# The order of work within the phases of a four-layer kernel, arranged anew

## The edit

The tables of steps have other numbers; what is computed, the shapes and the engine of each operation stay. In X, `l1_q` goes from step 1 to 3 and `l1_k` from 4 to 5, exps of several heads go a step earlier, the first of the four sums goes from step 5 to 7 and the second from 13 to 11, the third and fourth from 16 and 17 to 17 and 18. The split of the maxima (`SPLIT_MAX`) goes from step 16 to 13, its transposition (`l0_maxT`) from 18 to 17, and `split_lo` of layer 1 from step 11 to 13. In Y, the first maxima go from step 3 to 2, the last from 19 to 20, and `l3_x` now stands ahead of `l3_hidden`. The banks of `ps_work` follow the new order.

Within a step VectorE takes the maxima first, then the split of the maxima, then the weighing, the results of `ps_work` and the splits; TensorE takes the scores first, then the sums, then the fills.

```diff
--- before.py
+++ after.py
@@ -64,33 +64,31 @@
 
 
 STEPS = 26
-FILLS = {"X": {"l0_out": 0, "l1_q": 1, "l1_k": 4, "priorT": 11, "countT": 14, "l0_v": 14, "l0_maxT": 18,
-               "l0_self_v": 25},
-         "Y": {"l0_fT": 0, "l0_xT": 0, "l0_q": 2, "l0_k": 4, "l1_unfold0": 7, "l1_unfold1": 8, "l1_attnT": 11,
-               "l0_unfold0": 11, "l1_out": 12, "l0_unfold1": 12, "l2_out": 14, "l0_attnT": 16,
-               "l3_hidden": 18, "l3_x": 19, "l1_v": 19, "l3_adapt": 21, "l1_maxT": 24, "l0_self_k": 25,
-               "l0_self_qT": 25}}
-
-TAKES = {"X": {"l0_out": 0, "l1_q": 2, "l1_k": 4, "priorT": 11, "countT": 14, "l0_v": 16, "l0_maxT": 18,
-               "l0_self_v": 25},
-         "Y": {"l0_fT": 1, "l0_xT": 1, "l0_q": 2, "l0_k": 4, "l1_unfold0": 7, "l1_unfold1": 8,
-               "l0_unfold0": 12, "l1_out": 12, "l0_unfold1": 12, "l1_attnT": 13, "l2_out": 14, "l0_attnT": 17,
-               "l3_hidden": 19, "l3_x": 19, "l1_v": 19, "l3_adapt": 21, "l1_maxT": 24, "l0_self_k": 25,
-               "l0_self_qT": 25}}
-
-MAX_STEPS = {"X": (0, 1, 1, 1, 3, 4, 5, 5, 6, 7, 8, 8, 8, 10, 13, 13),
-             "Y": (3, 3, 4, 6, 6, 7, 7, 9, 10, 10, 12, 14, 15, 16, 18, 19)}
-EXP_STEPS = {"X": (0, 0, 1, 1, 2, 3, 3, 5, 5, 6, 7, 7, 7, 8, 9, 9),
+FILLS = {"X": {"l0_out": 0, "l1_q": 3, "countT": 19, "l1_k": 5, "priorT": 12, "l0_maxT": 17, "l0_self_v": 23,
+               "l0_v": 14},
+         "Y": {"l0_fT": 0, "l0_xT": 0, "l0_q": 2, "l0_k": 4, "l1_unfold1": 8, "l1_unfold0": 6, "l1_out": 12,
+               "l1_attnT": 11, "l0_unfold0": 11, "l0_unfold1": 14, "l2_out": 14, "l0_attnT": 15, "l3_hidden": 20,
+               "l3_x": 19, "l1_v": 20, "l1_maxT": 25, "l0_self_k": 25, "l3_adapt": 21, "l0_self_qT": 25}}
+
+TAKES = {"X": {"l0_out": 0, "l1_q": 4, "l1_k": 5, "priorT": 12, "countT": 19, "l0_v": 17, "l0_maxT": 18,
+               "l0_self_v": 23},
+         "Y": {"l0_fT": 1, "l0_xT": 2, "l0_q": 3, "l0_k": 4, "l1_unfold0": 8, "l1_unfold1": 8, "l0_unfold0": 12,
+               "l1_out": 12, "l0_unfold1": 14, "l1_attnT": 13, "l2_out": 14, "l0_attnT": 15, "l3_hidden": 21,
+               "l3_x": 19, "l1_v": 22, "l3_adapt": 21, "l1_maxT": 25, "l0_self_k": 25, "l0_self_qT": 25}}
+
+MAX_STEPS = {"X": (0, 1, 1, 1, 4, 4, 5, 6, 7, 8, 8, 8, 8, 11, 13, 13),
+             "Y": (2, 3, 4, 5, 6, 6, 7, 9, 10, 11, 12, 14, 15, 16, 18, 20)}
+EXP_STEPS = {"X": (0, 0, 1, 1, 2, 2, 3, 5, 5, 6, 6, 6, 7, 7, 8, 8),
              "Y": (0, 0, 2, 2, 3, 3, 4, 4, 5, 5, 6, 6, 7, 7, 9, 9)}
 
-SUM_STEPS = {"X": (5, 13, 16, 17), "Y": (3, 5, 8, 11)}
-COPY_STEPS = {"X": (13, 21), "Y": (6, 13)}
-
-SPLIT_MAX = {"X": 16, "Y": 20}
-SPLITS = {"X": (5, 7, 8, 11), "Y": (6, 6, 9, 12)}
-
-STEP_OF = {"dense_w": 6, "key_w": 9, "x_bo": 14, "max_bias": 18, "self_wv": 22, "self_w": 23,
-               "layer_norm": 24, "ln_end": 25}
+SUM_STEPS = {"X": (7, 11, 17, 18), "Y": (3, 5, 8, 10)}
+COPY_STEPS = {"X": (16, 23), "Y": (5, 11)}
+
+SPLIT_MAX = {"X": 13, "Y": 20}
+SPLITS = {"X": (6, 7, 9, 13), "Y": (6, 6, 9, 12)}
+
+STEP_OF = {"dense_w": 8, "key_w": 9, "x_bo": 14, "max_bias": 21, "self_wv": 22, "self_w": 23, "layer_norm": 24,
+           "ln_end": 25}
 WEIGH_LAG = 3
 
 DVE_HEADS = (0, 1, 2, 3, 7, 11)
```

## What the kernel has to compute

```python
x = x + _L0_cond_ref(x, fside_BxSxS_0, itok_B_18_1004, L0_cond_Wq, ...)          # 16 heads, softmax over 256 keys + self
x = x + _L1_cond_ref(x, mask_SxS_bk0, itok_Sx32_0_1023, mask_Sx32_bk1, ...)      # 16 heads, sparse or dense
x = x + _L2_cond_ref(x, itok_B_0_63, L2_cond_W, L2_cond_b)                       # x @ W[cat] + b[cat]
x = x + _L3_cond_ref(x, itok_B_0_8, L3_cond_W1, ..., L3_cond_beta)               # relu adapter, layer norm
```

## Baseline

| | before |
|---|---|
| median of 3 runs (lowest to highest) | 635.87 us (631.03 to 639.63) |
| profiled execution | 634.76 us, span 633.0 us |
| PE busy | 494.5 us (78%) |
| VectorE (DVE) busy | 462.1 us (73%) |
| ScalarE (ACT) busy | 265.7 us (42%) |
| GpSimd (POOL) busy | 214.6 us (34%) |
| mean granted TensorE clock | 0.918 |
| ACT exps waiting for PE scores (L792) | 98.5 us |
| DVE layer 1 maxima waiting for PE scores (L949) | 84.6 us |
| POOL weighing waiting for ACT exps (L1203) | 75.2 us |

### One profiled run, no edit

The page is one execution under the profiler, slowest core; times in us unless marked ns, Lnnn a source line. Parts: engine busy times, 40 slices in busy tenths (PEclk is TensorE's granted clock), DMA queues, the critical chain, the costliest instruction groups (busy, mean ns, idle before and its releaser), DMA issues. The chain is left out here.

```text
span 633.0 us, 11013 instructions
## 1 busy us (share of the span) xinstructions
PE 494.5 (78%) x3320; PEld 324.1 (51%) x3342; DVE 462.1 (73%) x1166; ACT 265.7 (42%) x490; POOL 214.6 (34%) x168
## 2 busy tenths in 40 slices
PE   4548686878798878997898779987988787848674
PEld 4415364555466545673566456654665445515242
DVE  5999277668669883989398947895698759459733
ACT  1204513815481447335553646264724462531430
POOL 9701200116623471428132833265223702000102
PEclk9858778988999999989999999899999989888787
DMA  5310313042303240314130522033022300230100
GB/s 173 100 35 2 92 42 103 2 125 61 104 10 94 84 115 2 100 36 138 28 100 18 122 62 76 26 100 101 25 76 67 102 2 3 67 100 1 50 20 17
DMA packets 48720, 40.80 MB, mean 64 GB/s; under 512 B 9395, under 2 KB 48692, under 8 KB 48692
## 3 DMA queue, kind: packets, MB, share of 16 engines
q1 hardware_dynamic: 47876, 40.06, 22.8%
q10 hardware_dynamic: 816, 0.39, 0.2%
HBM read 12.72 MB, written 2.10 MB: 23 GB/s over the span
## 5 line engine op out<-in xcount | busy, mean ns | idle before, releaser
L792 ACT ACTIVATE weights<-ps_exp 128x512 f32<-128x512 f32 x256 | 143.1, 600 | 103.7 <-PE ps_exp L556 98.5
L949 DVE CUSTOM_DVE_ANT_0 ps_max<-ps_max,max_bias 128x256 f32<-128x256 f32 x256 | 100.6, 457 | 84.7 <-PE ps_max L544 84.6
L1203 POOL TENSOR_TENSOR weights<-weights,key_w 128x512 f32<-128x512 f32 x60 | 102.2, 1734 | 75.2 <-ACT weights L792 75.2
L556 PE MATMUL ps_exp<-q_stack,k_stack 100*128 100x256 bf16 x512 | 98.7, 284 | 28.1 <-DMA q_stack<-maxT 19.9
L544 PE MATMUL ps_max<-k_stack,q_stack 97*128 97x256 bf16 x512 | 99.7, 291 | 25.2 <-DVE rowmax L942 11.7
L576 PE MATMUL ps_sum<-weights,vals 128*32 128x256 f32 x1024 | 70.0, 392 | 30.0 <-DVE weights L980 20.8
L942 DVE TENSOR_REDUCE rowmax<-ps_max 128x2 f32<-128x512 f32 x128 | 82.4, 683 | 14.0 <-PE ps_max L544 14.0
L544 PEld LDWEIGHTS ps_max<-k_stack,q_stack 97*128 97x128 bf16 x512 | 46.1, 101 | 60.4 <-DVE rowmax L942 23.9
L556 PEld LDWEIGHTS ps_exp<-q_stack,k_stack 100*128 100x128 bf16 x512 | 47.3, 101 | 54.8 <-issue 17.1
L980 DVE TENSOR_TENSOR weights<-weights,key_w 128x512 f32<-128x512 f32 x68 | 66.6, 1012 | 4.8 <-ACT weights L792 4.8
L576 PEld LDWEIGHTS ps_sum<-weights,vals 128*32 128x32 f32 x1024 | 28.1, 110 | 58.6 <-issue 22.9
(11 more groups left out here) (138 smaller groups left out, 784.5 us busy)
## 6 DMA issues: line engine op xcount, KB each, us to landing
q_stack<-parts SPq DMA_DIRECT2D x96, 128.0 KB, 2.4
k_stack<-parts SPq DMA_DIRECT2D x96, 128.0 KB, 2.4
f_in<-in_fside_BxSxS SPq DMA_DIRECT2D x8, 256.0 KB, 4.1
x_in<-in_x SPq DMA_DIRECT2D x8, 256.0 KB, 4.3
wc<-in_L_cond_W SPq DMA_DIRECT2D x8, 256.0 KB, 2.7
out<-x SPq DMA_DIRECT2D x8, 256.0 KB, 2.2
w<-in_w_all SPq DMA_DIRECT2D x2, 512.0 KB, 4.9
w<-in_w_all SPq DMA_DIRECT2D x1, 1024.0 KB, 7.6
```

The source lines that it names most:

```text
L556: last = mm(dst[:, k * S:(k + 1) * S], k_stack[layer][0:ROWS_EXP, at, k * P:(k + 1) * P], q_stack[layer][0:ROWS_EXP, at, :], start=not lay ...
L792: op(weights[:, e % RING, :], ps_exp[:, e % 2, :], ACT.Exp).then_inc(exp_done, 1)
L949: last = v.tensor_tensor_reduce(scores, scores, max_bias[:, k, :], 1.0, MAX_START, ALU.add, ALU.max, rowmax[1][:, k, slot(e):slot(e) + 1])
L1203: g.tensor_tensor(wt, wt, key_w[:], ALU.mult).then_inc(weighted_pool, 1)
```

## A guess before measuring

The prediction took TensorE to bound Y and VectorE to bound X, so only waits could go. It summed 2.0 + 0.7 - 0.5 = 2.2 us a turn, 15 us over some seven turns: 635.9 - 15 = 621 us, range 606 to 636.

## Measured

Faster: a run takes 6.3% less time than it did.

The kernel with the new order took 596.06 us (median of 4 executions, 593.03 to 597.35) against 636.29 us before (4 executions, 631.03 to 639.63): a ratio of 0.937 with a 95% interval of 0.929 to 0.944, 40 us less. The profiled execution has a span of 593.5 us where it was 633.0.

The account below looks back on a forecast made before the run.

Parts of the forecast that it names:

- Y is bound by TensorE, X by VectorE: Per turn of the middle: TensorE is busy 27.4 of Y's 28.5 us, VectorE 31.4 of X's 34.0.
- At the hand-over from X to Y, 2.0 us a turn: End of X: low split behind the maxima's split, transposition not behind the fourth sum; Y's first exps some 2 us earlier.
- The part about the fourth sum: End of X: the transposition no longer waits behind the fourth sum, itself waiting for GpSimd's last head; within the 2.0 us.
- GpSimd's chain starts earlier, so that the fourth sum needn't take the gain back: In X: two exps ahead of l1_q start GpSimd's ten heads earlier, protecting the hand-over's gain; no size of its own.
- l3_x ahead of l3_hidden spares VectorE 0.7 us of GpSimd's additions: In Y: the earlier l3_x copy makes GpSimd's additions overlap less with VectorE's split of the maxima; 0.7 us gained.
- The ends of the run keep their time: Ends of the run, with no second layer to overlap: their time should not change.
- A loss of 0.5 us a turn from the later l1_q, l1_k and low split: Layer 1's stack complete about 2 us later, l1_q and l1_k later: 0.5 us taken back.
- a rival 1 us more than is saved: Later l1_q, l1_k, low split: VectorE waits in X, TensorE at Y's start; 643 us, no chance of its own given.

## Afterwards

### Why the prediction missed

The main cause of the measured 40 us is that phase X got shorter, 28.2 us over its six full occurrences, and the largest part of that, 15.4 us, came from the order at its beginning. In X, TensorE scores heads, ScalarE takes the exp, and GpSimd and VectorE weigh them; before, TensorE put a 1.9 us projection of l1_q ahead of the exp of GpSimd's first head and then stood still for 2.2 us in front of the first sum. With the projection alone moved behind those exps the kernel took 617.9 us (ratio 0.979), with the first sum alone moved two steps later 625.6 us (0.986), with the whole early order 615.4 us (0.967). Summed over the six X phases, the early part alone gives 15.4 us and the end of X alone (split of the maxima, transposition, low split) 9.3. About 3 of the 28.2 us belong to TensorE's granted clock, which fell to its lower level inside five of these X phases before and inside two after. In X phases where it stayed at 1.00 the length went from 32.0 us to 29.6 with the early part alone, to 30.8 with the end of X alone, not at all with the order of Y alone, and to 27.9 with everything.

The prediction was 621 us, 15 us less, in a range of 606 to 636. It had the direction right, and 596 lies outside the range. The clock doesn't explain this: two executions at 0.927 before and 0.928 after took 628.75 and 595.28 us, still 33.5 us apart. Its steps:

- **Y is bound by TensorE, X by VectorE.** That Y gave little fits it: the seven Y phases gave 6.5 us, the X phases 28.2. For X it was read too simply. VectorE's 31.4 us of busy time held time in which it was blocked by GpSimd; over the whole run its busy time fell by 26.4 us with not one instruction less.
- **At the hand-over from X to Y, 2.0 us a turn, because the low split no longer stands ahead of the last maxima and the transposition is ahead of the fourth sum.** With this part alone the kernel took 622.8 us, and X was 1.5 us shorter (9.3 us over six), or 1.2 at a clock of 1.00. The mechanism is there and was sized too large: alone, the earlier split of the maxima runs into GpSimd's last head, and its first two operations take 1.09 and 0.96 us instead of 0.85 and 0.19. The part about the fourth sum was wrong for the kernel before: there the transposition started 0.96 us behind the end of that sum, and it was released by VectorE's split of the maxima.
- **GpSimd's chain starts earlier, so that the fourth sum needn't take the gain back.** This is the step that failed. The start was seen and was given no gain of its own, and TensorE's wait in front of the sums was not counted at all, though VectorE's weighing kept it waiting 20.8 us over the run, 2.2 us of it at the first sum of an X phase. Three exps of heads moved ahead of l1_q, and not two as the prediction had it. The early part moved GpSimd's start by 1.8 us and its end by 4.6, and shortened X by 2.6 us a turn, 2.4 at a clock of 1.00, more than the 2.2 us that the prediction had as its whole sum.
- **l3_x ahead of l3_hidden spares VectorE 0.7 us of GpSimd's additions.** Right in kind, but for another operation, and a little small: the cast that the prediction named stayed held up (0.88 us before, 0.99 after), while the subtraction behind it went from 1.07 to 0.19 us, 0.9 us a turn, and attention's products gained another 0.3. That l3_x did this is argued; the run moved all of Y. With Y's order alone the kernel took 617.6 us and a Y phase was 1.0 us shorter on average.
- **The ends of the run keep their time.** With Y's order alone they gave 5.9 us, in the whole change 4.8. Much of this goes with the clock: from the end of Y in turn 7 on, the kernel before took 97.6 us at a mean clock of 0.80, the one with Y's order alone 93.6 at 0.83, and the new one with the low split put back 91.2 at 0.89. Not all of it does: up to the end of X in turn 1 the whole change saved 2.8 us at the same clock (0.81 and 0.80).
- **A loss of 0.5 us a turn from the later l1_q, l1_k and low split, and as a rival 1 us more than is saved.** VectorE did wait longer for the first split of layer 1 (9.3 us over the run against 2.7), but of these 6.6 us 4.7 were paid back: the subtraction behind that wait took 1.30 us on average instead of 1.89, eight times. With l1_q alone later, an X phase was 2.0 us shorter, 1.6 at a clock of 1.00.

Per full turn the prediction had 2.2 us. At a clock of 1.00 the traces show 5.2: 4.2 in X and 1.0 in Y. The missing 3.0 us are 2.4 from the early part of X, 0.5 of loss that did not come, 0.3 more in Y and 0.6 that the whole change gives X beyond its parts, less 0.8 by which the hand-over was overrated.

### What to carry to other kernels

Where an engine works in strict order for several others, look for the first piece of work of the slowest chain behind it (here GpSimd's ten heads of 1.6 us) and see what stands ahead of that piece: a projection with time to spare delays the whole chain by about its own length (here 1.7 us for one of 1.9). Put a consumer so far behind its producer that its engine needn't stop in front of it, since the stop is paid by all that feed on what comes next. Take an engine's busy time as its work only if no other engine stretches it: compare minimum and median of the same shape, and where they differ by half, another order may win back a part. And compare phases at the same granted clock before a difference is put down to the edit: here half a microsecond per X phase, on average, was the clock alone.

### What the runs showed of the hardware

VectorE and GpSimd block one another more than was counted, and small operations suffer as much as large ones. At the end of Y the kernel before shows two additions of GpSimd and two small operations of VectorE beside them:

```profile
333.55 1.27 POOL L1252 TENSOR_TENSOR x_b<-x,ba 128x512 f32<-128x512 f32 x1 [4.70 <-ACT x L749]
333.97 0.88 DVE L966 CAST max_parts<-rowmax 128x32 bf16<-128x32 f32 x1
...
334.77 1.26 POOL L1253 TENSOR_TENSOR x_beta<-x,bet 128x512 f32<-128x512 f32 x1
334.89 1.20 DVE L968 TENSOR_TENSOR max_rest<-rowmax,max_parts 128x32 f32<-128x32 f32 x1
```

The cast and the subtraction each end within 0.1 us of the addition beside them, while without a neighbour they take 181 and 192 ns. The Trainium skill, "SBUF — State Buffer", section "Who interferes with whom", says that the port pair which the two engines share is an exclusive lock: between a VectorE instruction in a two-port mode, which a cast can enter, and a GpSimd instruction, whichever comes first holds it for its whole length and the other is blocked, and a VectorE instruction with two inputs in SBUF contends with a GpSimd instruction that reads SBUF. The trace agrees: both times the addition had started first, and VectorE's operation ended with it. It also says that `tensor_reduce` never contends on this chip. The trace agrees as far as it goes: in X, where GpSimd is busy more than half the time, the 128 layer 0 maxima took 674 to 695 ns each before, with a mean of 683 ns, and 680 after. They read PSUM, so no run here shows a `tensor_reduce` that reads SBUF beside GpSimd.

GpSimd pays as well. Ten heads take 16.2 us in one piece and one head 1.26 us at best, with a median of 1.72 us before and 1.63 after. With the low split moved out of GpSimd's chain, the last six heads took 9.3 us and not 10.3. Over the whole run six groups of VectorE's operations with two inputs in SBUF (both splits of layer 1, the weighing, two steps of the maxima's splits and the last product of layer 0's attention) fell by 26.5 us together, and GpSimd's weighing by 8.7 us, in the same number of instructions: the order of the work alone took that time away.

TensorE's granted clock fell to its lower level (1.2 GHz) also in the middle of the run, and what that cost depended on what stood there. At the beginning of an X phase of the kernel before, with a projection that took 3.68 us instead of 1.99, the phase became 1.3 us longer (32.0 to 33.4). In the new kernel with the low split put back, a fall some 23 us into X cost nothing (29.4 us at a mean clock of 0.94, 29.5 at 1.00).
